# Attention and expert feed-forward on one core: a hand-laid order of TensorE's instructions for even and odd heads, and PV copies moved to ScalarE

**Profile.** One profiled execution on the slowest core, in us unless ns is written; L12 is line 12 of the kernel. 1 busy time (PEld: TensorE's weight loads), 2 busy tenths in 40 slices (PEclk: granted clock), 3 DMA queues, 4 the chain that ended last, 5 costly groups with the idle time before them and its releaser, 6 DMA issues.

```text
span 906.9 us, 20700 instructions
## 1 busy us (share of the span) xinstructions
PE 854.5 (94%) x7929; PEld 522.5 (58%) x8058; DVE 792.9 (87%) x1157; ACT 708.3 (78%) x1398; POOL 629.9 (69%) x399
## 2 busy tenths in 40 slices
PE   4879999999999999999999999999998999999996
PEld 1245555555555555555555555555555788888885
DVE  6969999999999999999999999999995777777874
ACT  2479999999999999999999999999997433333330
POOL 2588888888788888888778888888651454444445
PEclk9989999999999999999999999999999999999999
DMA  6154222333323222233333322233312223332223
GB/s 169 43 146 106 64 63 62 68 71 86 74 64 74 63 63 62 64 75 71 80 72 65 73 63 63 63 67 75 72 28 60 94 94 107 106 87 76 73 96 116
DMA packets 80228, 70.72 MB, mean 78 GB/s; under 512 B 53506, under 2 KB 57858, under 8 KB 80002
## 3 DMA queue, kind: packets, MB, share of 16 engines
q1 hardware_dynamic: 80130, 69.39, 31.0%
HBM read 22.86 MB, written 2.23 MB: 28 GB/s over the span
## 4 chain that ended last, share of the span: by engine, by line
ACT 41%; PE 36%; DVE 11%; issue 7%; POOL 3%; DMA 2%; SPq 1%; ACTq 0%; POOLq 0%; DVEq 0%
ACT prob L1007 31%; PE pE L570 7%; PE ring L448 7%; ACT qk_raw L964 7%; DVE nmax L749 6%; PE pO L476 5%; PE ring L637 4%; PE pE L637 4%; PE pE L672 3%; PE pO L672 3%; ACT o_sum L973 2%; PE ring L535 1%; DVE qk_aug L846 1%; DVE raw_w L846 1%; DMA qk_swap<-qk_raw 0%
## 5 line engine op out<-in xcount | busy, mean ns | idle before, releaser
L749 DVE TENSOR_REDUCE nmax<-ring 128x1 bf16<-128x1024 f32 x512 | 602.7, 1222 | 39.9 <-PE ring L448 26.9
L1007 ACT ACTIVATE prob<-pE 128x512 bf16<-128x512 f32 x1024 | 556.7, 620 | 23.5 <-PE pE L570 11.2
L570 PE MATMUL pE<-qk_aug 128*128 128x512 bf16 x957 | 340.5, 381 | 16.6 <-DMA qk_aug<-nmax_t 5.2
L448 PE MATMUL ring<-qk_aug 128*128 128x512 bf16 x962 | 297.5, 386 | 15.6 <-DMA qk_aug<-qk_rope 6.1
L476 PEld LDWEIGHTS pO<-vt,prob 128*128 128x128 bf16 x4096 | 201.2, 98 | 118.6 <-issue 1.1
L476 PE MATMUL pO<-vt,prob 128*128 128x65 bf16 x4096 | 229.1, 194 | 0.8 <-DVE o_sum L755 0.3
L448 PEld LDWEIGHTS ring<-qk_aug 128*128 128x128 bf16 x1024 | 93.6, 98 | 92.4 <-DVE nmax L749 32.7
L1068 POOL TENSOR_TENSOR qk_cos<-qk_raw,cos 128x1024 bf16<-128x1024 bf16 x62 | 131.5, 2122 | 21.1 <-DVE qk_rope L744 11.9
L570 PEld LDWEIGHTS pE<-qk_aug 128*128 128x128 bf16 x1024 | 94.8, 97 | 84.4 <-ACT prob L1007 61.6
L1072 POOL TENSOR_TENSOR qk_swap<-qk_swap,sin 128x1024 bf16<-128x1024 bf16 x62 | 131.6, 2123 | 15.0 <-DMA qk_swap<-qk_raw 15.0
L1079 POOL TENSOR_TENSOR qk_rope<-qk_cos,qk_swap 128x1024 bf16<-128x1024 bf16 x62 | 131.4, 2120 | 5.4 <-POOL qk_swap L1072 5.4
(11 more groups left out here) (155 smaller groups left out, 785.1 us busy)
## 6 DMA issues: line engine op xcount, KB each, us to landing
qk_swap<-qk_raw SPq DMA_DIRECT2D x128, 128.0 KB, 2.3
qk_aug<-qk_rope SPq DMA_DIRECT2D x128, 128.0 KB, 2.4
arena<-gates SPq DMA_DIRECT2D x64, 256.0 KB, 5.0
out_dram<-sum SPq DMA_DIRECT2D x7, 256.0 KB, 2.3
raw_w<-in_w_upT SPq DMA_DIRECT2D x4, 384.0 KB, 3.4
qk_aug<-nmax_t SPq DMA_DIRECT2D x64, 2.0 KB
xtok<-in_xtok SPq DMA_DIRECT2D x1, 1024.0 KB
nmax_t<-nmax SPq DMA_TRANSPOSE x63, 2.3
```

Source lines behind the costliest of these rows:

```text
L448: mm = pe.matmul(ring[:, r, half * 512:half * 512 + 512], q_aug[:, par, h, q * P:q * P + P], k_aug[:, par, h, half * 512:half * 512 + 512] ...
L570: pe.matmul(pE[:, at % SLOTS, :], k_aug[:, par, h, kt * P:kt * P + P], q_aug[:, par, h, qh * HALF:qh * HALF + HALF], start=True, stop=True ...
L749: dve.tensor_reduce(nmax[:, hp, q:q + 1], ring[:, r, :], AX.X, ALU.max, negate=True).then_inc(max_done, 1)
L1007: act.activation(prob[:, s % PBUF, :], pE[:, at % SLOTS, :], ACT.Exp, scale=SCALE).then_inc(e_done, 1)
```

**Old kernel.**

- time, median of 3 runs: 908.8 us (907.11 to 908.94)
- the profiled execution's own time: 908.73 us
- its span: 906.9 us
- granted TensorE clock: 0.995
- busy share of PE, DVE, ACT, POOL: 94%, 87%, 78%, 69%
- attention heads end, about: 690 us

**Task.**

```python
q = x @ Wq.T + bq; k = x @ Wk.T + bk; v = x @ Wv.T + bv   # split into 16 heads, rope on q and k
scores = einsum('bhqd,bhkd->bhqk', q, k) * scale
attn = softmax(scores, axis=-1)
out = einsum('bhqk,bhkd->bhqd', attn, v) @ Wo.T + bo
x = layernorm(x + out)
```

**Patch.** TensorE's loop becomes two written-out sequences, `even_head` and `odd_head`. The projections move to other steps (K to steps 6 and 7 of even heads, Q to 1 and 7 and the second V half to 12 of odd ones). ScalarE copies the first PV half of every head, after step 10, and now also the second half of odd heads, after step 2 of the next head; VectorE copies the second half of even heads only. Reciprocals, GpSimd's `scale` and the queue's transposes and swaps take other places.

```diff
-PV_AT = {6: (0, 1, 2), 7: (3, 4)}
-PV_LATE = {0: (5,), 1: (6,), 2: (7,)}
+RECIP_AT = (5, 7)
...
+        if n + 2 < NB * PAIRS:
+            found.update({6: [("k", 0, n + 2)], 7: [("k", 1, n + 2)]})
+        if n + 1 < NB * PAIRS:
+            found[7] = [("v", 0, n + 1)] + found.get(7, [])
     else:
         if n + 3 < NB * PAIRS:
-            found.update({0: ("q", 0, n + 3), 2: ("q", 1, n + 3)})
+            found.update({1: [("q", 0, n + 3)], 7: [("q", 1, n + 3)]})
         if n + 1 < NB * PAIRS:
-            found[5] = ("v", 1, n + 1)
+            found[12] = [("v", 1, n + 1)]
...
+            def score(g, s):
+                at = entry(g, s)
+                pe.wait_ge(e_done, slot_free(at))
+                pe.matmul(pE[:, at % SLOTS, :], k_aug..., q_aug...).then_inc(e_full, 1)
+            def next_scores(g, u):
+                m = 8 * g + u + LEAD
+                if m < NB * NH * KT:
...
+                    pe.wait_ge(max_done, m - 1)
+                    for half in range(2):
+                        score_mm(m % 2, of // 2 % 2, of % 2, m % KT, half)
+            def product(g, half, *tiles):
...
+                for k in tiles:
+                    if k == 0 and (g or half):
+                        pe.wait_ge(out_copied, g * 2 + half)
+                    pe.wait_ge(e_done, entry(g, 8 * half + k) + 1)
+                    pv_mm(g // 2 % 2, g % 2, half, k)
...
+            def even_head(g):
+                score(g, 0)
+                product(g - 1, 1, 5)
+                score(g, 1)
+                next_scores(g, 0)
+                score(g, 2)
+                product(g - 1, 1, 6, 7)
+                score(g, 3)
+                next_scores(g, 1)
+                score(g, 4)
+                score(g, 5)
+                product(g, 0, 0)
+                next_scores(g, 2)
+                score(g, 6)
+                product(g, 0, 1, 2, 3)
+                projections(g, 6)
+                next_scores(g, 3)
+                score(g, 7)
+                projections(g, 7, 0, 1)
+                product(g, 0, 4)
+                projections(g, 7, 1, 2)
+                next_scores(g, 4)
+                score(g, 8)
+                product(g, 0, 5)
+                score(g, 9)
+                next_scores(g, 5)
+                product(g, 0, 6)
+                score(g, 10)
+                score(g, 11)
+                product(g, 0, 7)
+                next_scores(g, 6)
+                score(g, 12)
+                score(g, 13)
+                product(g, 1, 0)
+                next_scores(g, 7)
+                product(g, 1, 1)
+                score(g, 14)
+                product(g, 1, 2, 3)
+                score(g, 15)
+                product(g, 1, 4)
+            def odd_head(g):
+                score(g, 0)
+                next_scores(g, 0)
+                score(g, 1)
+                product(g - 1, 1, 5)
+                projections(g, 1)
+                product(g - 1, 1, 6)
+                score(g, 2)
+                product(g - 1, 1, 7)
+                next_scores(g, 1)
+                score(g, 3)
+                score(g, 4)
+                next_scores(g, 2)
+                score(g, 5)
+                product(g, 0, 0, 1, 2)
+                score(g, 6)
+                score(g, 7)
+                next_scores(g, 3)
+                product(g, 0, 3)
+                projections(g, 7)
+                score(g, 8)
+                next_scores(g, 4)
+                score(g, 9)
+                product(g, 0, 4)
+                score(g, 10)
+                product(g, 0, 5, 6, 7)
+                next_scores(g, 5)
+                score(g, 11)
+                score(g, 12)
+                projections(g, 12)
+                next_scores(g, 6)
+                product(g, 1, 0, 1)
+                score(g, 13)
+                product(g, 1, 2)
+                score(g, 14)
+                next_scores(g, 7)
+                product(g, 1, 3)
+                score(g, 15)
+                product(g, 1, 4)
...
@@ VectorE
-                    if u == 1 and g:
-                        copy_out(g - 1, (g + 1) % 2)
-                    if u == 2 and g:
+                    if u == 0 and g % 2:
+                        copy_out(g - 1, 0)
+                    if g and u == RECIP_AT[g % 2] and g < NB * NH - 1:
                         reciprocals(g - 1, (g + 1) % 2)
...
@@ ScalarE
                         if kind in "qk" and half == 0:
-                            act.wait_ge(cos_done[k], n - 1)
-                            act.wait_ge(swap_in[k], n * 32)
+                            act.wait_ge(rope_done["qk".index(kind)], n - 1)
...
-                    if s == 11:
-                        copy_first_half(g)
+                    if s == 2 and g and g % 2 == 0:
+                        copy_half(g - 1, 1)
+                    if s == 10:
+                        copy_half(g, 0)
+            copy_half(NB * NH - 1, 1)
...
@@ GpSimd
                     rotate_sin(n, 0)
+                    if g > 1:
+                        scale(g - 2, 0)
+                    rotate_add(n, 0)
                     bias(n, 1)
                     rotate_cos(n, 1)
-                    rotate_add(n, 0)
                     if g > 1:
                         scale(g - 1, 1)
...
-                    scale(g - 1, 0)
```

More of the change, by code:

```diff
@@ L67, in odd_products @@
     found = {}
[L68 to L75, removed]
+    if g == 0:
+        found.update({0: [("q", 0, 2)], 2: [("q", 1, 2)], 4: [("k", 0, 2)], 6: [("k", 1, 2)], 10: [("v", 0, 1)]})
+    elif g % 2 == 0:
+        if n + 2 < NB * PAIRS:
+            found.update({6: [("k", 0, n + 2)], 7: [("k", 1, n + 2)]})
+        if n + 1 < NB * PAIRS:
+            found[7] = [("v", 0, n + 1)] + found.get(7, [])
     else:
         if n + 3 < NB * PAIRS:
-            found.update({0: ("q", 0, n + 3), 2: ("q", 1, n + 3)})
+            found.update({1: [("q", 0, n + 3)], 7: [("q", 1, n + 3)]})
         if n + 1 < NB * PAIRS:
-            found[5] = ("v", 1, n + 1)
+            found[12] = [("v", 1, n + 1)]
     return found
@@ L90, in count_entries @@
             row.append(at)
-            at += 1 + (s in odd_products(g))
+            at += 1 + len(odd_products(g).get(s, []))
         first.append(row)
@@ L106, in odd_entry @@
     for g in range(NB * NH):
-        for s, x in odd_products(g).items():
-            if x == (kind, half, n):
-                return ENTRY[g][s] + 1
+        for s, found in odd_products(g).items():
+            if (kind, half, n) in found:
+                return ENTRY[g][s] + 1 + found.index((kind, half, n))
 def slot_free(i):
@@ L387, in spread_next, with swap_biased @@
                 spread(n % 2, h)
+            def swap_biased(n, k):
+                sp.wait_ge(rope_done[k], n - 1)
+                sp.wait_ge(biased[k], n - 1)
+                swap(k)
             spread_next(1, 0, 0)
@@ L395, in _ @@
                     turn_maxima(g + 1)
[L396 to L400, removed]
+                if g % 2 == 0 and n > 1:
+                    turn_over(n - 2)
                 if g + 1 < NB * NH:
@@ L403, in _ @@
                     maxima((g + 1) // 2 % 2, (g + 1) % 2)
-                if g % 2 and n:
-                    turn_over(n - 1)
                 if g % 2 and n + 2 < NB * PAIRS:
                     spread_next(n + 2, 0, g)
+                if g == 0:
+                    swap_biased(2, 0)
+                if g % 2 == 0 and n + 2 < NB * PAIRS:
+                    swap_biased(n + 2, 1)
+                if g % 2 and n + 3 < NB * PAIRS:
+                    swap_biased(n + 3, 0)
                 if g < 4:
@@ L412, in _ @@
             sp.dma_start(w3, a["w_downT"]).then_inc(ld_w3, 16)
+            turn_over(NB * PAIRS - 2)
             turn_over(NB * PAIRS - 1)
@@ L558, in router @@
                 mm.then_inc(logit_full, 1)
[L560 to L628, removed]
@@ new lines, in score @@
+            def score(g, s):
+                at = entry(g, s)
+                pe.wait_ge(e_done, slot_free(at))
+                pe.matmul(pE[:, at % SLOTS, :], k_aug[:, g // 2 % 2, g % 2, s % 8 * P:s % 8 * P + P],
+                          q_aug[:, g // 2 % 2, g % 2, s // 8 * HALF:s // 8 * HALF + HALF],
+                          start=True, stop=True).then_inc(e_full, 1)
+            def next_scores(g, u):
+                m = 8 * g + u + LEAD
+                if m < NB * NH * KT:
+                    of = m // KT
+                    if m % KT == 0:
+                        pe.wait_ge(aug_in[of % 2], of // 2 * 48 + 32)
+                    pe.wait_ge(max_done, m - 1)
+                    for half in range(2):
+                        score_mm(m % 2, of // 2 % 2, of % 2, m % KT, half)
@@ new lines, in product, with projections @@
+            def product(g, half, *tiles):
+                if g < 0:
+                    return
+                for k in tiles:
[3 more added lines that the diff above has]
+                    pv_mm(g // 2 % 2, g % 2, half, k)
```

(124 more changed lines are left out.)

**After the run.** New time over old: 0.9707, so faster.

The kernel takes 881.06 us (878.73 to 883.57, four runs) against 908.26 us for the kernel before (907.11 to 908.94): a ratio of 0.9707, with a 95% interval of 0.9678 to 0.9737.

A forecast was written before the change was run, and what follows sets the result against it. VectorE was taken to bind the attention heads: 10.01 us of work less 0.17 for the copy, plus 0.12 idle, gives 9.96 us instead of 10.25, about 17 us over 60 heads. Forecast 892 us, between 883 and 905.

The forecast's parts named there:

- the 0.29 us a head that the prediction summed: Attention heads: from 10.25 us to 9.84 + 0.12 = 9.96 us, 0.29 less; over 60 heads about 17 us.
- 0.17 rested on the copy: VectorE in attention: the PV copy of 0.34 us leaves every second head, 0.17 us a head less, floor 9.84 us.
- The other term, 0.12 us a head: VectorE's idle wait for TensorE's scores in a head: 0.24 us before, half of it kept under the new order.
- VectorE's own work in a head: Attention stage: period 10.25 us less 0.24 us idle gives 10.01 us of VectorE work, so VectorE binds.
- That TensorE had room, and that the order decides whether the scores for the maximum come in time: TensorE in attention: weight loads waited 28.6 and 9.0 us in 300; score products should fit each 1.17 us VectorE step.
- The idle time of VectorE that was to remain, 0.12 us a head: VectorE waiting for scores: gaps of 0.9 to 1.6 us mostly absorbed by two score buffers, leaving 0.12 us a head.
- That the copy costs nothing on ScalarE, which stays under VectorE: ScalarE in attention: the 0.27 us copy adds 0.14 us a head, from about 9.6 to about 9.7, still under VectorE.
- The way to the other side, bursts of PV tiles that make the scores late and bring 920 us: Attention: bursts of four PV tiles and projections raise VectorE's idle to 0.6 us, head 10.44 us; chance of slower 0.13.

**Why the prediction was too small.**

The prediction had the direction right and put the gain at 17 us with VectorE as the engine that binds. The measured gain is 27 us, and the main cause is another: **TensorE and ScalarE wait for each other inside a head, and the new order of TensorE's instructions cuts these waits. With the new order and the copy left on VectorE, the kernel took 883.8 us, which is 24 of the 27 us; with the copy alone it took 915.8 us, 7.8 more than before.** So the right direction was in good part luck: of the 0.29 us a head that the prediction summed, 0.17 rested on the copy, which by itself made the kernel slower. The other term, 0.12 us a head for what the order does to VectorE's idle time, is about 7 us where the order brought 24.

The moved reciprocals, GpSimd steps and queue transfers are in the 883.8 us too. They do not bring the gain by themselves: with all of them in place and only a half of TensorE's new order, the kernel took 903.8 or 922.1 us. Whether TensorE's order brings all of it without them was not tried.

**The step that failed: VectorE's own work in a head was taken as the period of a head, 10.25 us, less the idle time marked in it, 0.24 us, so that VectorE with 10.01 us would bind.** The chain of work that ended last, from 400 to 430 us of the kernel before, does not pass through VectorE at all; but for 6% without work shown ("issue"), it goes back and forth between ScalarE and TensorE:

```profile
by line: ACT prob L1007 48.0%; PE ring L448 12.6%; PE pE L570 12.0%; ACT qk_raw L964 10.9%; PE pO L476 9.0%; issue 6.3%; ACT o_sum L973 3.8%; ACTq L1017 0.1%
```

The last heads of the kernel before, which have fewer projections, show what VectorE needs when nothing holds it. Its timeline there, with start, duration, line, operation and count:

```profile
659.28 0.42 DVE L755 COPY o_sum<-pO 128x260 f32<-128x260 f32 x1
659.62 1.22 DVE L749 TENSOR_REDUCE nmax<-ring 128x1 bf16<-128x1024 f32 x1
660.75 0.20 DVE L759 RECIPROCAL recip<-o_sum 128x8 f32<-128x8 f32 x1
660.86 7.97 DVE L749 TENSOR_REDUCE nmax<-ring 128x1 bf16<-128x1024 f32 x7
668.74 0.42 DVE L755 COPY o_sum<-pO 128x260 f32<-128x260 f32 x1
```

The same work, copy included, takes 668.74 - 659.28 = 9.46 us. So VectorE had 0.79 us a head to spare, not 0.24. The rest did not show as idle: a maximum lasts 1.22 us but the next can start 1.13 us after it ((7.97 - 1.22) / 6), so a wait of up to 0.09 us hides behind the end of the one before. The 1.13 us are not peculiar to the last heads: in the middle of the attention of the kernel with the copy left on VectorE, five maxima in a row take 5.74 us, 1.13 from start to start. And the gap after the reciprocal was a wait for TensorE's scores, though it is not marked as one and the prediction counted it as work:

```profile
415.49 0.20 DVE L759 RECIPROCAL recip<-o_sum 128x8 f32<-128x8 f32 x1
415.81 1.23 DVE L749 TENSOR_REDUCE nmax<-ring 128x1 bf16<-128x1024 f32 x1
```

The scores of this maximum end on TensorE at 415.77 us (415.18 + 0.59, shown below), and it starts at 415.81; in the last heads the next maximum starts before the reciprocal has ended (660.75 + 0.20, against 660.86). With a true floor of 9.46 us in a head of 10.25, taking 0.17 us off VectorE can give little, and the kernel with the copy alone moved was 7.8 us slower.

**That TensorE had room, and that the order decides whether the scores for the maximum come in time: half right.** TensorE's own work in a head is about 9.5 us at the distances between two starts: 0.216 us for each of 68 wide products in a pair, about 0.0305 for each of 128 PV products, 0.22 for each of two V halves, 19.0 us a pair. ScalarE's is about 9.4: 38 entries of 0.48 us (as from 413.78 to 415.21 us, three exponentials in 1.43 us) and two copies of 0.27, 18.8 us a pair. With VectorE's 9.46 the three lie within 0.1 us of each other, and none of them alone accounts for 10.25. So the room was there, but what the order decided was above all whether TensorE and ScalarE wait for each other. TensorE and ScalarE are tied together by three slots in PSUM, and before the change each waited for the other in a different part of the head. TensorE's weight loads in steps 3 to 6, kernel before, with the idle time ahead of them:

```profile
423.73 0.10 PEld L570 LDWEIGHTS pE<-qk_aug 128*128 128x128 bf16 x1 [0.39 <-ACT prob L1007]
...
424.22 0.10 PEld L570 LDWEIGHTS pE<-qk_aug 128*128 128x128 bf16 x1 [0.16 <-ACT qk_raw L964]
424.71 0.23 PEld L462 LDWEIGHTS pE<-wqkv,xT 128*128 128x128 bf16 x4 [0.39 <-ACT prob L1007]
425.20 0.10 PEld L570 LDWEIGHTS pE<-qk_aug 128*128 128x128 bf16 x1 [0.27 <-ACT prob L1007]
```

Here three projection results crowd into ScalarE's queue, TensorE has no PV tile to fill the time, and it stops for a free slot. In the second half it is the other way round, as the timelines of ScalarE and of TensorE show, kernel before:

```profile
415.69 3.63 ACT L1007 ACTIVATE prob<-pE 128x512 bf16<-128x512 f32 x6
419.21 0.38 ACT L973 ACTIVATE o_sum<-pO 128x260 f32<-128x260 f32 x1
```

```profile
415.18 0.59 PE L448 MATMUL ring<-qk_aug 128*128 128x512 bf16 x2
415.61 0.53 PE L476 MATMUL pO<-vt,prob 128*128 128x65 bf16 x12
415.98 0.38 PE L570 MATMUL pE<-qk_aug 128*128 128x512 bf16 x1
416.19 0.41 PE L476 MATMUL pO<-vt,prob 128*128 128x65 bf16 x8
```

Six exponentials stretch over 3.52 us (415.69 to 419.21), 0.59 each instead of 0.48, since TensorE works off scores for the maximum, a lump of three PV tiles (12 products) and one of two before it has issued more than one new product for ScalarE. What is lost in either half is not made up in the other. The new order spreads the projections over the head and sets PV tiles where TensorE would wait. Then a pair of heads takes 19.46 us, 9.73 a head, and of the 19.46 us 19.0 are TensorE's own work: its lost time falls from 0.75 us a head to 0.23. That the waits fall for this reason is read from the timelines; what the runs show is the worth of the order as a whole.

**The idle time of VectorE that was to remain, 0.12 us a head: mis-sized.** By the true floor, 9.46 - 0.17 = 9.29 us, VectorE still waits 0.44 us in a head of 9.73; before, it waited 0.79. In this count the head is shorter by 0.35 us of waiting and by 0.17 us of the copy, but the second is no gain of its own: with the copy put back on VectorE a pair took only 0.15 us more, 0.07 a head.

**That the copy costs nothing on ScalarE, which stays under VectorE: wrong in the old order.** There the added copy lengthened its head by all of its 0.27 us, for it stands in the stretch in which TensorE waits for ScalarE. Nor does ScalarE stay under VectorE: with three copies a pair its own work is about 9.5 us a head, against VectorE's 9.29. In the new order the price of the copy can't be told: 881.1 us with it and 883.8 without it, with overlapping ranges. The Trainium skill, in "Perfetto Trace Analysis", section "Optimizing Scalar/DVE Operations", says that offloading some work to ScalarE may make sense if VectorE is saturated. The condition was not met here (9.46 us of work in 10.25), and the run with the copy alone bears it out: 0.9% slower than the kernel before.

**The way to the other side, bursts of PV tiles that make the scores late and bring 920 us: did not come, but the mechanism exists.** With the new sequence and the projections at their old steps the kernel took 922.1 us, with VectorE waiting 22.8 us for scores in 300. With the projections at the new steps under the old loop it took 903.8 us. These two have the copy on ScalarE as well, so they are set against the kernel with the copy alone moved (915.8 us): one half of the order, with the smaller moves, brings 12 us less, the other 6 more, and both together 35 less.

What holds a head at 9.73 us rather than 9.5 now was not tried. The chain of work that ended last runs through GpSimd for 44% of the span in the kernel after, with 20% in which the engine waited for nothing that the profile shows. Yet from 300 to 600 us no other compute engine is listed as waiting for GpSimd itself, and TensorE waits at most 3.9 us for the transfers that bring it the rope results and row maxima. Whether GpSimd's rope and the swaps it waits for set the rest stays open.

**What to carry to other kernels.**

Where three engines are each busy over 90%, take an engine's own work from the distance of two starts in a stretch where nothing holds it, not from the span less the marked idle time. If several engines then have 5 to 10% to spare and the period is still longer than any of them needs, the order within the period is the thing to change: count for each step what one engine hands over and what the other takes, and spread the lumps. Judge an order as a whole, since half of it can be slower than none.

**What the runs showed of the hardware.**

A maximum over 1024 columns of PSUM lasts 1.22 us in the trace but takes VectorE 1.13 us when they follow each other without a wait; a PV copy lasts 0.42 us and takes it 0.34. On ScalarE an exponential of 512 columns has a mean of 620 ns before and 706 ns after, while the distance between starts, where they follow each other without a wait, is about 0.48 us in both (413.78 to 415.21 for three before, 410.81 to 412.24 for three after). So a longer mean here is no slower engine.

The Trainium skill, in "Perfetto Trace Analysis", section "Identifying the Most-Contended Engine", takes the occupancy of VectorE and ScalarE as a fair measure of how close they are to their limit. Here the measurement decides otherwise by some per cent: VectorE was busy 9.79 of 10.25 us (96%) in a head in which it had 9.46 us of work (92%), and ScalarE 10.01 us (98%) with about 9.4 us of work.
